# A recurrence's tanh halves on ScalarE: high 0, full 0, high 1, full 1 becomes high 0, high 1, full 0, full 1

## The chip, the core and the metric

The kernel runs on one core of a Trainium2 chip. The metric is the device time of one execution in microseconds (us). A core has TensorE (PE in the profile, with its weight loads shown apart as PEld), VectorE (DVE), ScalarE (ACT), GpSimd (POOL) and SyncE (SP), each with a queue of instructions of its own that it works through in order. They wait for one another through semaphores only.

## The reference

The input `x` is 32 batches of 512 time steps of 512 features; `cond` is 32 x 512. Two layers, each with a residual sum:

```python
ys  = cond / sqrt(512)
d   = rsqrt(einsum('bi,io->bo', ys*ys, W0*W0) + 1e-8)
x   = x + einsum('bsi,io->bso', x * ys[:, None, :], W0) * d[:, None, :]   # layer 0
xw  = einsum('ntd,dh->nth', x, Wx) + b
h_t = tanh(xw_t + h_{t-1} @ Wh)          # layer 1: 512 steps, one behind the other
x   = x + h                              # h_0 = cond
```

## The kernel before, in words

All work stands with features on the 128 partitions, in FC = 4 chunks of 128 features; a time step has B = 32 columns. The 512 steps are cut into NBLK = 32 blocks of STEPS = 16. While the recurrence works on block i, the products of layer 0 and of the input part of layer 1 (`layer0_unit`, `layer1_unit`, both through `product`, L654) are made for block i + 1, and block i + 2 is loaded, transposed and scaled. Each engine has its own program for a block (`block_body`); blocks run in a loop from block 2 to block 30. The programs of VectorE, ScalarE and GpSimd hold two blocks per turn of that loop (14 turns), that of PE one. The first blocks and the last two stand outside the loop.

A step of the recurrence goes round four engines' queues:

- PE, `step` (L693): 16 cross matmuls (L700: the low weights `wh_lo` by the high half of h), first those that need only half 0 of h, behind a wait for high half 0 (L703), then those of half 1, behind a wait for high half 1 (L710). Then 16 main matmuls (L719: the high weights `wh_hi` by the high and the low half of h), the first eight behind a wait for low half 0, the others behind one for low half 1 (L715). Then one unit of product: six matmuls of 512 columns (L659 to L661). In the last block there are no products any more; `keep_clock` (L631) puts four such matmuls there.
- VectorE: for each of the two halves of the 512 outputs `pre_high` (L468) and `pre_cross` (L475), which together make the sum `pre` from PE's results and `xw`. Then, by the step, one piece of other work: a transpose in (L437) or out (L463) or the scaling of a product of layer 0 (L446). Then `h_low` (L483) for each half.
- ScalarE, `step` (L554): for each half a tanh to fp16, the high half of h (L557), and the same tanh to fp32, the full h (L558). After them, by the step, `x1_high` (L547), `xs_high` (L540) or `xw_out` (L552).
- `h_low` waits for the full h (L482), then takes the fp16 high half from it, scaled by 1024: that is the low half of h, which the main matmuls need. It is two instructions on VectorE: the subtraction, and the read of an accumulator (`lo_max`), which raises the semaphore that PE waits for.

Every step of the four is a link of one chain: main matmuls, `pre`, tanh, low half, main matmuls of the next step. The order in each queue is written out by hand and is the same in all steps, but for the other work that a step holds. The wait on VectorE ahead of `h_low` raises a semaphore itself, so it is an instruction of its own.

Of the kernel before, what the change touches and what calls it, by code (L numbers as in the profile page):

```python
# [48 lines left out]
def i_is(value, number):  # L49

    return isinstance(value, int) and value == number


def cond_resid_kernel(nc, x, cond, w0, wx, wh, bias, out):
# [15 lines left out]
    with ExitStack() as ctx:  # L70
# [15 lines left out]
        def raw_chunks(w, k):  # L86

            return w[:, k, :].rearrange("p (q m f) -> p m q f", q=NQ, m=FC)

        def part_chunks(w, k):  # L90

            return w[:, k, :].rearrange("p (m q f) -> p m q f", q=NQ, m=FC)
# [33 lines left out]
        def xs_columns(grp):  # L126
            return xs[:, grp].rearrange("p c t b -> p c (t b)")
# [36 lines left out]
        def run_blocks(engine, block_body, pairs):  # L164


            for i in range(FIRST, LOOP_FROM):
                block_body(i, i >= 0, i >= -1, True, i % 2)
            if pairs:
                with nc.Fori(0, (LOOP_TO - LOOP_FROM) // 2, engines=[engine.engine], hint_back_edge=True) as j:  # L170
                    for parity in range(2):
                        block_body(j * 2 + (LOOP_FROM + parity), True, True, True, parity)
            else:
                with nc.Fori(LOOP_FROM, LOOP_TO, engines=[engine.engine], hint_back_edge=True) as i:
                    block_body(i, True, True, True, None)
            for i in range(LOOP_TO, NBLK):
                block_body(i, True, i + 1 < NBLK, i + 2 < NBLK, i % 2)
# [353 lines left out]
        @block.scalar  # L531
        def _(act):
            a = nc.scalar

            def xs_high(n, grp):
                act.wait_ge(xs_ready, n * NG + grp + 1)

                if grp == 0 and not i_is(n, 0):
                    act.wait_ge(z_done, n * FC)
                a.activation(xs_hi[:, :, grp * GCOLS:(grp + 1) * GCOLS], xs_columns(grp), ACT.Copy).then_inc(xs_hi_ready, 1)  # L540

            def x1_high(n, m, par):
                act.wait_ge(x1_ready, n * FC + m + 1)

                if m == 0 and not i_is(n, 0):
                    act.wait_ge(xw_done, n * FC)
                a.activation(x1_hi[:, m, :], x1[:, par, m, :], ACT.Copy).then_inc(x1_hi_ready, 1)  # L547

            def xw_out(n, m, par):

                act.wait_ge(xw_done, n * FC + m + 1)
                a.activation(xw[:, par, m, :], mm_ps[m][:], ACT.Identity, bias=bias_t[:, m:m + 1]).then_inc(xw_ready, 1)  # L552

            def step(n, s):  # L554
                for half in range(2):
                    act.wait_ge(pre_ready[half], n + 1)
                    a.activation(h_parts[:, HALVES[half], 0, :], pre[:, HALVES[half]], ACT.Tanh).then_inc(h_hi_ready[half], 1)  # L557
                    a.activation(h_ps[:, HALVES[half], s % (2 * GROUP), :], pre[:, HALVES[half]],  # L558
                                 ACT.Tanh).then_inc(h_ready[half], 1)

            def block_body(i, rec, prod, turn, par):
                if i_is(i, -2):

                    act.wait_ge(ys_sq_ready, 1)
                    a.activation(table_warm[:], ys_sq[:, :, 0], ACT.Sqrt)
                    act.wait_ge(w0_in, NQ * 16)
                    for k in range(FC):
                        a.activation(part_chunks(w0_hi, k), raw_chunks(w0_raw, k), ACT.Copy).then_inc(w0_hi_ready, 1)
                    for grp in range(NG):
                        xs_high(0, grp)  # L570
                    return
                if i_is(i, -1):

                    act.wait_ge(d_var_ready, 1)
                    a.activation(d_root[:], d_var[:], ACT.Sqrt).then_inc(d_root_ready, 1)

                    act.wait_ge(wx_in, NQ * 16)
                    for k in range(FC):
                        a.activation(part_chunks(wx_hi, k), raw_chunks(wx_raw, k), ACT.Copy).then_inc(wx_hi_ready, 1)
                    act.wait_ge(wh_in, NQ * 16)  # L580
                    for k in range(FC):
                        a.activation(part_chunks(wh_cols, k), raw_chunks(wh_raw, k), ACT.Copy).then_inc(wh_cols_ready, 1)

                    act.wait_ge(bias_in, NQ * 16)
                    a.activation(table_warm[:], bias_t[:], ACT.Tanh)
                    for m in range(FC):
                        x1_high(0, m, 0)
                    for grp in range(NG):
                        xs_high(1, grp)
                    for m in range(FC):  # L590
                        xw_out(0, m, 0)
                    return
                for s in range(STEPS):
                    if rec:
                        step(i * STEPS + s, s)
                    if prod:
                        if s in X1_HIGH_AT:
                            x1_high(i + 1, X1_HIGH_AT[s], 1 - par)
                    if turn and s in XS_HIGH_AT:
                        xs_high(i + 2, XS_HIGH_AT[s])  # L600
                    if prod and s in XW_OUT_AT:
                        xw_out(i + 1, XW_OUT_AT[s], 1 - par)

            with nc.allow_non_contiguous_dma(reason="512 values of the bias, once"):
                bias_quarters = bias.rearrange("(q c f) -> q f c", q=NQ, c=FC)
                for q in range(NQ):
                    act.dma_start(bias_t[q * SQ:(q + 1) * SQ], bias_quarters[q]).then_inc(bias_in, 16)
            run_blocks(act, block_body, True)
# [162 lines left out]
```

## Time and profile before

| | |
|---|---|
| median of 3 runs | 1287.27 us (1285.12 to 1290.18) |
| span of the profiled execution | 1287.5 us |
| PE busy | 1258.5 us, 98% |
| DVE busy | 979.4 us, 76% |
| POOL busy | 654.4 us, 51% |
| ACT busy | 569.8 us, 44% |
| chain that ended last | PE 91%, DVE 4%, issue 3%, ACT 1% |

The span runs from the first to the last instruction of one profiled execution; it stands 0.2 us above the median of the timed runs. A row of the timeline gives the start in us from the span's start, the duration, the engine, the line of the kernel, the operation, and what it writes and reads; in brackets stands how long the engine had been idle before and what ended that. "issue" is time in which the engine waited for nothing that the profile shows. Matmuls are pipelined, so the start of a weight load says more on when PE came to a piece of work than the end of a matmul.

### The profile page before, as it was taken

The numbers are of one execution on the slowest core, as the hardware profiler recorded it, in microseconds if no ns is written. First come the engines' busy times: TensorE is split into PE (matmuls) and PEld (weight loads), VectorE is DVE, ScalarE is ACT, GpSimd is POOL, SyncE is SP. The second block draws the span as 40 slices with busy tenths as digits, with TensorE's granted clock in tenths as the row PEclk, the third lists the DMA queues.
The fourth block names the chain that finished last, engine by engine and source line by source line (L and its number), as shares of the span: only waits on it lengthen the run. The fifth ranks groups of instructions, "written<-read, shape, count | busy, mean of one in ns | idle before, by whom it ended". The sixth has DMA issues, their size and how long they took to land.

```text
span 1287.5 us, 52205 instructions
## 1 busy us (share of the span) xinstructions
PE 1258.5 (98%) x19692; PEld 1019.6 (79%) x19692; DVE 979.4 (76%) x4775; ACT 569.8 (44%) x2449; POOL 654.4 (51%) x513
## 2 busy tenths in 40 slices
PE   9699999999999999999999999999999999999987
PEld 7588888887878888888878888888787888878875
DVE  6677777787777778777778777777877777877756
ACT  3244444443444444444444444444444444444432
POOL 3654554565455465455555545546554545654410
PEclk8799999999999999999999999999999999999999
DMA  8103222221222221222221122222022222212102
GB/s 166 33 3 67 68 52 64 65 45 38 65 66 49 66 65 24 59 65 52 63 66 43 40 66 66 50 65 65 22 61 66 53 62 65 47 35 65 35 19 51
DMA packets 139819, 71.43 MB, mean 55 GB/s; under 512 B 6976, under 2 KB 138176, under 8 KB 139712
## 3 DMA queue, kind: packets, MB, share of 16 engines
q1 hardware_dynamic: 139136, 70.35, 24.4%
q14 instruction: 82, 0.67, 0.2%
q8 instruction: 25, 0.41, 0.1%
q10 hardware_dynamic: 576, 0.00, 0.0%
HBM read 36.77 MB, written 33.55 MB: 55 GB/s over the span
## 4 chain that ended last, share of the span: by engine, by line
PE 91%; DVE 4%; issue 3%; ACT 1%; POOL 1%; DMA 0%; DVEq 0%; SPq 0%; POOLq 0%
PE mm_ps L659 20%; PE rec_ps L719 19%; PE mm_ps L661 17%; PE mm_ps L660 17%; PE rec_ps L700 16%; PE mm_ps L631 1%; DVE pre_hi L468 1%; ACT h_parts L557 1%; DVE pre L475 0%; DMA w_raw<-in_L_cond_weight_dram 0%; DVE h_parts L483 0%; PE h_ps L650 0%; POOL x L267 0%; DVE x L349 0%; DVE xs L358 0%
## 5 line engine op out<-in xcount | busy, mean ns | idle before, releaser
L557 ACT ACTIVATE h_parts<-pre 128x64 f16<-128x64 f32 x1024 | 254.9, 249 | 659.0 <-DVE pre L475 659.0
L468 DVE SCALAR_TENSOR_TENSOR pre_hi<-rec_ps,wh_down,xw 128x64 f32<-128x64 f32 x1024 | 243.6, 279 | 208.2 <-PE rec_ps L719 201.3
L700 PEld LDWEIGHTS rec_ps<-h_parts,wh_lo 128*128 128x128 f16 x8192 | 240.5, 96 | 146.6 <-issue 128.3
L719 PE MATMUL rec_ps<-h_parts,wh_hi 128*128 128x64 f16 x8192 | 326.3, 193 | 2.6 <-DVE lo_max L483 2.6
L267 POOL TENSOR_TENSOR x<-zd,x_t 128x512 f32<-128x512 f32 x128 | 164.5, 1285 | 294.0 <-DVE zd L446 286.6
L700 PE MATMUL rec_ps<-h_parts,wh_lo 128*128 128x32 f16 x8192 | 292.1, 177 | 5.9 <-ACT h_parts L557 4.9
L719 PEld LDWEIGHTS rec_ps<-h_parts,wh_hi 128*128 128x128 f16 x8192 | 272.7, 97 | 4.8 <-DVE lo_max L483 2.8
L483 DVE CUSTOM_DVE_ANT_1 h_parts<-h_ps,h_parts 128x64 f16<-128x64 f32 x1024 | 204.3, 214 | 69.5 <-ACT h_ps L558 55.6
L475 DVE SCALAR_TENSOR_TENSOR pre<-rec_ps,wh_down_lo,pre_hi 128x64 f32<-128x64 f32 x1024 | 238.9, 275 | 0.0
L659 PE MATMUL mm_ps<-x_hi,wx_lo 128*128 128x512 f32 x512 | 223.5, 437 | 9.9 <-DVE wx_lo L416 8.6
L272 POOL TENSOR_TENSOR x_lo<-x,x_hi 128x512 fp32r<-128x512 f32 x124 | 159.8, 1289 | 142.7 <-ACT x_hi L547 142.7
L659 PE MATMUL mm_ps<-xs_hi,w_lo 128*128 128x512 f32 x512 | 221.5, 433 | 0.0
L558 ACT ACTIVATE h_ps<-pre 128x64 f32<-128x64 f32 x1024 | 214.1, 209 | 0.0
L261 POOL TENSOR_TENSOR xs_lo<-xs,xs_hi 128x512 fp32r<-128x512 f32 x127 | 169.5, 1336 | 75.3 <-ACT xs_hi L540 75.3
L661 PE MATMUL mm_ps<-x_lo,wx_hi 128*128 128x512 f32 x512 | 203.0, 396 | 0.0
L661 PE MATMUL mm_ps<-xs_lo,w_hi 128*128 128x512 f32 x512 | 201.7, 394 | 0.0
L660 PE MATMUL mm_ps<-x_hi,wx_hi 128*128 128x512 f32 x512 | 201.2, 393 | 0.0
L660 PE MATMUL mm_ps<-xs_hi,w_hi 128*128 128x512 f32 x512 | 199.7, 390 | 0.0
L255 POOL TENSOR_TENSOR xs<-x_t,ys_t 128x512 f32<-128x512 f32 x124 | 160.8, 1296 | 48.9 <-DVE x_t L437 48.9
L659 PEld LDWEIGHTS mm_ps<-x_hi,wx_lo 128*128 128x128 f32 x512 | 97.6, 191 | 22.2 <-DVE wx_lo L416 9.0
L661 PEld LDWEIGHTS mm_ps<-x_lo,wx_hi 128*128 128x128 f32 x512 | 96.9, 189 | 21.6
L661 PEld LDWEIGHTS mm_ps<-xs_lo,w_hi 128*128 128x128 f32 x512 | 96.0, 188 | 21.4
(64 smaller groups left out, 1126.9 us busy)
## 6 DMA issues: line engine op xcount, KB each, us to landing
x_rows<-in_x_dram SPq DMA_DIRECT2D x128, 256.0 KB, 5.2
out_dram<-y_rows SPq DMA_DIRECT2D x256, 128.0 KB, 2.5
w_raw<-in_L_cond_weight_dram SPq DMA_DIRECT2D x4, 256.0 KB, 4.7
wx_raw<-in_L_cond_Wx_dram SPq DMA_DIRECT2D x4, 256.0 KB, 8.6
wh_raw<-in_L_cond_Wh_dram SPq DMA_DIRECT2D x4, 256.0 KB, 10.6
bias_t<-in_L_cond_b_dram ACTq DMA_DIRECT2D x4, 0.5 KB, 2.0
cond_rows<-in_cond_dram SPq DMA_DIRECT2D x4, 16.0 KB, 1.8
```

The lines of the kernel that those rows point to most:

```text
L261: g.tensor_tensor(xs_lo[:, :, cols], xs_columns(grp), xs_hi[:, :, cols].bitcast(FP32), ALU.subtract).then_inc(xs_lo_ready, 1)
L267: g.tensor_tensor(x1[:, par, m, :], zd[:, m % 2, :], x_t[:, par, m].rearrange("p t b -> p (t b)"), ALU.add).then_inc(x1_ready, 1)
L468: v.scalar_tensor_tensor(out=pre_hi[:, HALVES[half]], in0=rec_ps[half][:, :, 0, 0:B], scalar=wh_down[:], in1=xw[:, par, HALVES[half], s * ...
L475: v.scalar_tensor_tensor(out=pre[:, HALVES[half]], in0=rec_ps[half][:, :, 1, 0:B], scalar=wh_down_lo[:], in1=pre_hi[:, HALVES[half]], op0= ...
L483: v.tensor_tensor_reduce(out=h_parts[:, HALVES[half], 1, :], in0=h_ps[:, HALVES[half], s % (2 * GROUP), :], in1=h_parts[:, HALVES[half], 0 ...
L557: a.activation(h_parts[:, HALVES[half], 0, :], pre[:, HALVES[half]], ACT.Tanh).then_inc(h_hi_ready[half], 1)
L558: a.activation(h_ps[:, HALVES[half], s % (2 * GROUP), :], pre[:, HALVES[half]], ACT.Tanh).then_inc(h_ready[half], 1)
L659: mm(mm_ps[m][:], w_l[:, k, cols(m)], v_h[:, k, :], start=(k == 0), stop=False)
L660: mm(mm_ps[m][:], w_h[:, k, cols(m)], v_h[:, k, :], start=False, stop=False)
L661: last = mm(mm_ps[m][:], w_h[:, k, cols(m)], v_l[:, k, :], start=False, stop=(k == FC - 1))
L700: mm(rec_ps[half][:, m % 2, 1, 0:B], wh_lo[:, k, cols(m)], h_parts[:, k, 0, :], start=(m % 2 == 0 and k == 0), stop=False, skip_group_chec ...
L719: last = mm(rec_ps[half][:, m % 2, :, 0:B], wh_hi[:, k, cols(m)], h_parts[:, k, :, :], start=False, stop=(m % 2 == 1 and k == FC - 1), ski ...
```

## The change

In ScalarE's part of a step, both fp16 tanh halves are issued first, then both fp32 tanh halves. The wait for the second half of `pre` moves up with the second fp16 tanh. The four instructions, their operands and the semaphores that they raise stay the same.

```diff
@@ -555,6 +555,7 @@
                 for half in range(2):
                     act.wait_ge(pre_ready[half], n + 1)
                     a.activation(h_parts[:, HALVES[half], 0, :], pre[:, HALVES[half]], ACT.Tanh).then_inc(h_hi_ready[half], 1)
+                for half in range(2):
                     a.activation(h_ps[:, HALVES[half], s % (2 * GROUP), :], pre[:, HALVES[half]],
                                  ACT.Tanh).then_inc(h_ready[half], 1)
```

## Rows read from the trace of the kernel before

**Rows 1.** Busy times of PE, and all engines over the stretch of whole steps
```profile
PE 1258.5 (98%) x19692; PEld 1019.6 (79%) x19692; DVE 979.4 (76%) x4775; ACT 569.8 (44%) x2449; POOL 654.4 (51%) x513
...
core 0: us, PE busy (x) PEld busy (x) DVE busy (x) ACT busy (x) POOL busy (x), PEclk, DMA share, GB/s
62.00:1232.00 1170.00, 1162.51 (x18665) 942.97 (x18664) 900.52 (x4531) 534.62 (x2326) 620.29 (x488) 1.00 0.24 54
```

**Rows 2.** Timeline of one ordinary step: start, duration, engine, line, operation
```profile
599.63 0.28 DVE L475 SCALAR_TENSOR_TENSOR pre<-rec_ps,wh_down_lo,pre_hi 128x64 f32<-128x64 f32 x1
...
599.82 0.28 DVE L475 SCALAR_TENSOR_TENSOR pre<-rec_ps,wh_down_lo,pre_hi 128x64 f32<-128x64 f32 x1
599.94 0.26 ACT L557 ACTIVATE h_parts<-pre 128x64 f16<-128x64 f32 x1 [1.50 <-DVE pre L475]
600.10 0.21 ACT L558 ACTIVATE h_ps<-pre 128x64 f32<-128x64 f32 x1
600.25 0.24 ACT L557 ACTIVATE h_parts<-pre 128x64 f16<-128x64 f32 x1
600.39 0.21 ACT L558 ACTIVATE h_ps<-pre 128x64 f32<-128x64 f32 x1
600.49 0.23 DVE L483 CUSTOM_DVE_ANT_1 h_parts<-h_ps,h_parts 128x64 f16<-128x64 f32 x1 [0.39 <-ACT h_ps L558]
600.64 0.08 DVE L483 DVE_READ_ACCUMULATOR2_ANT lo_max<- 128x1 f32 x1
...
600.93 0.08 DVE L483 DVE_READ_ACCUMULATOR2_ANT lo_max<- 128x1 f32 x1
601.02 0.53 PEld L719 LDWEIGHTS rec_ps<-h_parts,wh_hi 128*128 128x128 f16 x16
601.47 0.19 PEld L659 LDWEIGHTS mm_ps<-xs_hi,w_lo 128*128 128x128 f32 x1
```

**Rows 3.** Timeline of a step in which VectorE transposes ahead of h_low
```profile
604.63 0.26 ACT L557 ACTIVATE h_parts<-pre 128x64 f16<-128x64 f32 x1 [1.68 <-DVE pre L475]
...
605.33 0.18 DVE L483 CUSTOM_DVE_ANT_1 h_parts<-h_ps,h_parts 128x64 f16<-128x64 f32 x1
605.45 0.08 DVE L483 DVE_READ_ACCUMULATOR2_ANT lo_max<- 128x1 f32 x1
605.47 0.23 DVE L483 CUSTOM_DVE_ANT_1 h_parts<-h_ps,h_parts 128x64 f16<-128x64 f32 x1
```

**Rows 4.** Timeline at VectorE's stalls: the first, one in the loop, the last
```profile
92.83 0.23 DVE L483 CUSTOM_DVE_ANT_1 h_parts<-h_ps,h_parts 128x64 f16<-128x64 f32 x1 [0.15 <-issue]
...
621.03 0.26 ACT L557 ACTIVATE h_parts<-pre 128x64 f16<-128x64 f32 x1 [1.13 <-DVE pre L475]
...
621.74 0.18 DVE L483 CUSTOM_DVE_ANT_1 h_parts<-h_ps,h_parts 128x64 f16<-128x64 f32 x1
622.02 0.08 DVE L483 DVE_READ_ACCUMULATOR2_ANT lo_max<- 128x1 f32 x1
...
1256.26 0.26 ACT L557 ACTIVATE h_parts<-pre 128x64 f16<-128x64 f32 x1 [1.50 <-DVE pre L475]
...
1256.81 0.23 DVE L483 CUSTOM_DVE_ANT_1 h_parts<-h_ps,h_parts 128x64 f16<-128x64 f32 x1 [0.39 <-ACT h_ps L558]
1257.24 0.08 DVE L483 DVE_READ_ACCUMULATOR2_ANT lo_max<- 128x1 f32 x1 [0.21 <-issue]
...
1257.58 0.08 DVE L483 DVE_READ_ACCUMULATOR2_ANT lo_max<- 128x1 f32 x1
...
1257.94 0.76 PEld L631 LDWEIGHTS mm_ps<-xs_hi,w_hi 128*128 128x128 f32 x4
```

**Rows 5.** The chain in order of time: start, us, what; issue at loop turns
```profile
215.42 0.90 issue
...
1127.89 1.04 issue
```

**Rows 6.** Timeline of a step of the last block
```profile
1254.80 0.08 DVE L483 DVE_READ_ACCUMULATOR2_ANT lo_max<- 128x1 f32 x1
1254.94 0.58 PEld L719 LDWEIGHTS rec_ps<-h_parts,wh_hi 128*128 128x128 f16 x16
...
1255.44 0.76 PEld L631 LDWEIGHTS mm_ps<-xs_hi,w_hi 128*128 128x128 f32 x4
```

## The prediction, made before the changed kernel ran

> **What bounds the kernel now.** I read the busy shares first, then one ordinary step in order of time, then the steps that don't look like it. TensorE (PE) is busy for 98% of the span, and for 1162.5 of 1170 us in the stretch of whole steps, at a granted clock of 1.00 [rows 1]. So a step lasts as long as PE's own queue: 16 cross matmuls (L700), 16 main matmuls (L719), six of a product. ScalarE and VectorE only have to deliver in time. The question of this change is therefore how much time each delivery has in hand, and whether there are steps that have none.
>
> Count from a step's first tanh, 599.94 in the ordinary step [rows 2]. Today: high 0 at 0, full 0 at 0.16, high 1 at 0.31, full 1 at 0.45. VectorE starts the low half 0 (L483) at 0.55, that is 0.39 behind the start of full 0, and the read of its accumulator, the instruction that releases PE, stands at 0.70; the second read stands at 0.99. PE comes to its first main weight load at 601.02, which is 1.08 (402 steps are like it: 1.06 to 1.09, a dozen 1.02), and leaves the main matmuls at 601.47, which is 1.53. How long PE needs after the read is seen where PE does wait: read at 1254.80, weight load at 1254.94, 0.14 [rows 6]. So the first low half is deliverable at 0.84 and wanted at 1.08: 0.24 in hand. The second is deliverable at 1.13 and wanted half of 0.45 later than the first, at 1.30: 0.17 in hand.
>
> **The change part by part.** No instruction is added or removed, and ScalarE's waits stay two a step. What moves is full 0, behind high 1 and thus behind the wait for pre 1; full 1 hardly moves; high 1 moves forward.
>
> *High 1.* The second pre starts 0.19 after the first (599.82 against 599.63), and high 0 starts 0.31 after the first pre [rows 2]. With the same lag high 1 starts at 0.20 instead of 0.31. In an ordinary step that buys nothing: PE doesn't wait for it.
>
> *Full 0.* The trace has no high 1 that waited, so its follower is bounded by the two pitches that it has: 0.16 behind a tanh that waited (599.94 to 600.10), 0.14 behind one that didn't (600.25 to 600.39) [rows 2]. I take 0.16, since high 1 will wait: full 0 at 0.36, bounds 0.34 and, if high 1 were to start no earlier than today's 0.31, 0.45. Full 1 follows at 0.50. Everything ScalarE does after that starts 0.05 later, in front of an idle time of 1.50 us that it had before this step's first tanh [rows 2]; that costs nothing.
>
> *Low halves.* Low 0 starts at 0.36 + 0.39 = 0.75, reads at 0.90 (+0.15) and releases PE at 1.04. Low 1 comes right behind, 0.02 to 0.03 after the read as in a step in which VectorE was busy (605.45 to 605.47 [rows 3]): start 0.93, read 1.08, release 1.22 against 1.30. So in ordinary steps, whose weight load stands at 1.06 to 1.09, PE still isn't late: cost 0, with only some 0.03 in hand on the first half and 0.08 on the second. The steps in which VectorE transposes or scales between pre and low 0 start it at 0.70 today (604.63 to 605.33 [rows 3]); they move to 0.75 and come out the same. VectorE's sum behind the low halves ends 0.09 later; in the ordinary step it has an idle time of 0.24 before the next pre_hi on which the cost can vanish.
>
> The steps that do have a price are those in which PE already waits for the low half.
>
> (a) *Stalls of VectorE's own queue: 31 steps*, first at 92.83, last at 1257.24 [rows 4], two in each turn of the 32-step loop, always at the same step. Between the low half and its read (the first time just ahead of the low half) VectorE waits for nothing but issue. The read then stands at 0.99 (621.03 to 622.02) or 0.98 (1256.26 to 1257.24) after the first tanh, instead of 0.70 to 0.82, and the next weight load follows the second read by 0.36 (1257.58 to 1257.94). These steps are bound by the low half today. Does the stall end at a fixed time, or a fixed time after VectorE passed its wait for full 0? In the one at 621 VectorE is busy until 0.70, in the one at 1256 low 0 starts at 0.55 and the read comes 0.43 behind; the read is equally late in both. In both the wait for full 0 was released at the same time, before which VectorE's queue couldn't go on. So I take the stall to start there and to move with full 0: 0.36 - 0.16 = 0.20 each, 31 x 0.20 = 6.0 us (rounded down for the first, whose stall lies ahead of low 0). Bounds: 0 (the stall ends at a time set earlier) to 0.20.
>
> By the Trainium skill, "Runtime: NRT & Kernel Launch", section "Instruction fetch mechanics", engines get their instructions in blocks of 256, the next one fetched while the current one runs, and the cost of crossing into the next is mostly hidden. Here the read that stands at 0.98 says that it isn't hidden where the engine behind it waits. If crossing were a transfer already under way, as that page has it, the price of (a) would be 0 and the sum 5.
>
> (b) *First steps behind a loop turn: 14.* Each turn costs issue time on the chain, from 215.42 to 1127.89 (13 such pieces [rows 5]), and the very first step is like them. PE is then out of work, starts as soon as high 0 is there, and is held by the low half, as in the last block: read at 0.70, load at 0.84, next load at 0.70 + 0.64 = 1.34 [rows 6]. After: 1.04 + 0.45 = 1.49. 14 x 0.15 = 2.1.
>
> (c) *The turn itself.* VectorE can't turn before it has passed the wait for full 1, 0.05 later: 13 x 0.05 = 0.7.
>
> (d) *The last block*, where PE has four fill matmuls a step instead of six: 10 plain steps at 0.15 = 1.5, and 4 in which VectorE transposes, between 0 and 0.15, taken at 0.08 = 0.3. The last step's tail: 0.1.
>
> High 1's earlier arrival helps the cross matmuls of (b) and (d), but the low half ends last there. **Sum:** 6.0 + 2.1 + 0.7 + 1.5 + 0.3 + 0.1 = 10.7, on a span of 1287.5: 1298.2. The median of the runs is 0.2 below that span, so I predict **1298 us**, 0.8% slower.
>
> **The rivals.** *Not slower by what can be measured: the stalls don't move.* If the stall's end is set ahead of the wait for full 0, the read stays at 0.98, since the new 0.90 is earlier, and (a) is worth 0. Left is 4.7: **1292**. For it: the read at 0.98 twice, in steps with very different VectorE work. Against: the stall at 92.83 lies one instruction earlier and ends earlier too, as one would expect of a stall that starts where the queue stands; and the step at 1256 follows steps of another length than that at 621, so an end fixed by something several steps back should differ.
>
> *Much slower: ordinary steps become bound by the low half.* It decides at full 0 = 1.07 - 0.39 - 0.15 - 0.14 = 0.39, only 0.03 beyond the 0.36 taken. At the upper bound of 0.45 PE would wait 0.06 in each of some 400 ordinary steps, 24 to 26 us, and (a) to (d) would rise to some 18: **1330**. Just past the point, at 0.40, it is some 4 to 6 us on top of the forecast. For it: the margin is thin. Against: each piece of the sum is a lag that repeats to within 0.01 in the trace.
>
> *Faster.* There would have to be a wait of PE for high 1 that isn't followed by one for the low half; I found none.
>
> **How the numbers follow.** Forecast 0.55 (1295 to 1301), stalls that don't move 0.27 (1291 to 1294), ordinary steps bound 0.14 (1302 to 1330), faster 0.04. The range 1291 to 1306 leaves out the upper part of the third case and the last, and some of the edges. This kernel's measurement can tell about 0.5% (6.4 us) from no change: slower 0.69, same 0.27, faster 0.04.
>
> **What would show it.** In the trace after: high 1 at 0.20, full 0 at 0.36, low 0 at 0.75, read at 0.90, with PE's weight load still at 1.07 and steps of 2.35 us: the ordinary steps are right. A weight load at read + 0.14 in them: the third case. In the 31 stall steps the read at 1.17 and a step longer by 0.2 confirm (a), a read at 0.98 refutes it. In the last block, steps of 2.31 instead of 2.16. I am wrong altogether if full 0 doesn't come later, or if ScalarE's order changes the time at which the first tanh starts.

## The result, and the profile after

| | before | after |
|---|---|---|
| median of 6 runs each, taken together | 1288.0 us (1285.1 to 1291.1) | 1302.0 us (1296.5 to 1303.6) |
| ratio, 95% interval | | 1.0091 (1.0063 to 1.0118) |
| span of the profiled execution | 1287.5 us | 1299.2 us |
| setup: span's start to the first tanh | 66.3 us | 67.7 us |
| first tanh to last tanh (512 steps) | 1214.3 us | 1224.5 us |
| chain that ended last | PE 91%, DVE 4% | PE 83%, DVE 9% |

The change costs 0.9%. In the profiled executions it is 11.7 us, of which 10.2 lie between the first and the last tanh, where the sum had 10.6, with 0.1 more behind the last one. The page after, busy times and the engines' shares of the chain; DVE's higher busy time is not more work, since its 4775 instructions are the same ones as in [rows 1]:

```profile
PE 1263.7 (97%) x19692; PEld 1020.3 (79%) x19692; DVE 1025.5 (79%) x4775; ACT 593.6 (46%) x2449; POOL 653.2 (50%) x513
...
PE 83%; DVE 9%; issue 4%; ACT 2%; POOL 1%; DMA 0%; DVEq 0%; SPq 0%; ACTq 0%; POOLq 0%
```

**An ordinary step after** (timeline; it answers to [rows 2]; "x2" merges two neighbours of one kind, with the duration of both):

```profile
605.65 0.45 ACT L557 ACTIVATE h_parts<-pre 128x64 f16<-128x64 f32 x2 [1.59 <-DVE pre L475]
606.01 0.35 ACT L559 ACTIVATE h_ps<-pre 128x64 f32<-128x64 f32 x2
606.40 0.23 DVE L483 CUSTOM_DVE_ANT_1 h_parts<-h_ps,h_parts 128x64 f16<-128x64 f32 x1 [0.58 <-ACT h_ps L559]
606.54 0.08 DVE L483 DVE_READ_ACCUMULATOR2_ANT lo_max<- 128x1 f32 x1
606.62 0.23 DVE L483 CUSTOM_DVE_ANT_1 h_parts<-h_ps,h_parts 128x64 f16<-128x64 f32 x1
606.73 0.53 PEld L720 LDWEIGHTS rec_ps<-h_parts,wh_hi 128*128 128x128 f16 x16
...
607.18 0.19 PEld L660 LDWEIGHTS mm_ps<-xs_hi,w_lo 128*128 128x128 f32 x1
```

Counted from 605.65, full 0 starts at 0.36, low 0 at 0.75, its read at 0.89, PE's main weight load at 1.08 and the product's at 1.53, the last two as in [rows 2]. Low 0 is 0.2 later here, and PE doesn't wait for it: ordinary steps last 2.34 us in both kernels. The read comes that much later in 98 ordinary steps; in 334 others VectorE did other work ahead of low 0 already, and there it comes 0.07 to 0.08 later.

**A stall step after** (it answers to the second part of [rows 4]):

```profile
626.75 0.45 ACT L557 ACTIVATE h_parts<-pre 128x64 f16<-128x64 f32 x2 [1.07 <-DVE pre L475]
...
627.49 0.23 DVE L483 CUSTOM_DVE_ANT_1 h_parts<-h_ps,h_parts 128x64 f16<-128x64 f32 x1
627.92 0.08 DVE L483 DVE_READ_ACCUMULATOR2_ANT lo_max<- 128x1 f32 x1 [0.21 <-issue]
628.06 0.63 PEld L720 LDWEIGHTS rec_ps<-h_parts,wh_hi 128*128 128x128 f16 x16 [0.17 <-DVE lo_max L483]
...
628.62 0.19 PEld L660 LDWEIGHTS mm_ps<-x_hi,wx_lo 128*128 128x128 f32 x1
```

A gap stands at the same place, between low half and read, but it is longer: low 0 starts only 0.03 later (0.74 instead of 0.71), while the read is at 1.17 where it was at 0.99. PE, 0.14 behind the read, now idles, and the profile names the low half as what it waits for. In the view of who waited for whom (us in total, times, longest) this is new after:

```profile
PEld rec_ps L720 <- DVE lo_max L483: 15.4, 60, 2.7
...
DVE lo_max L483 <- issue: 6.2, 30, 0.2
```

where before had:

```profile
PEld rec_ps L719 <- DVE lo_max L483: 2.8, 2, 2.5
...
DVE lo_max L483 <- issue: 0.2, 1, 0.2
```

Before, VectorE was busy in these steps until shortly ahead of the read, and the 0.10 us between low half and read in [rows 4] carry no bracket; now they are 0.20 and have one, 30 times.

**A step of the last block after** (it answers to [rows 6]): read 0.89 behind the first tanh, load 0.14 behind the read, next load 0.45 behind that, at 1.48.

```profile
1261.92 0.45 ACT L557 ACTIVATE h_parts<-pre 128x64 f16<-128x64 f32 x2 [1.59 <-DVE pre L475]
...
1262.81 0.08 DVE L483 DVE_READ_ACCUMULATOR2_ANT lo_max<- 128x1 f32 x1
...
1262.95 0.52 PEld L720 LDWEIGHTS rec_ps<-h_parts,wh_hi 128*128 128x128 f16 x16 [0.26 <-DVE lo_max L483]
...
1263.40 0.19 PEld L632 LDWEIGHTS mm_ps<-xs_hi,w_hi 128*128 128x128 f32 x1
```

**The loop turns after** (chain in order of time; they answer to [rows 5]) are pieces of the same size:

```profile
218.05 1.00 issue
...
1136.90 0.99 issue
```

### The profile page after: what moved, and what is told of

It is laid out like the page before. It is cut to its first block, busy times and chain, and to the rows that moved or that the text cites. A ratio compares the mean times of both kernels' runs of the same rounds, so it can differ in the third digit from the quotient of the medians.

```text
span 1299.2 us, 52205 instructions
## 1 busy us (share of the span) xinstructions
PE 1263.7 (97%) x19692; PEld 1020.3 (79%) x19692; DVE 1025.5 (79%) x4775; ACT 593.6 (46%) x2449; POOL 653.2 (50%) x513
## 4 chain that ended last, share of the span: by engine, by line
PE 83%; DVE 9%; issue 4%; ACT 2%; POOL 1%; DMA 0%; DVEq 0%; SPq 0%; ACTq 0%; POOLq 0%
PE rec_ps L720 19%; PE mm_ps L660 19%; PE mm_ps L662 16%; PE mm_ps L661 16%; PE rec_ps L701 14%; DVE pre_hi L468 3%; DVE pre L475 1%; ACT h_parts L557 1%; DVE h_parts L483 1%; DVE y_rows L463 1%; DVE zd L446 1%; DVE lo_max L483 1%; ACT h_ps L559 0%; DMA w_raw<-in_L_cond_weight_dram 0%; PE h_ps L651 0%
## 5 line engine op out<-in xcount | busy, mean ns | idle before, releaser
L557 ACT ACTIVATE h_parts<-pre 128x64 f16<-128x64 f32 x1024 | 229.9, 257 | 646.9 <-DVE pre L475 646.9
L483 DVE CUSTOM_DVE_ANT_1 h_parts<-h_ps,h_parts 128x64 f16<-128x64 f32 x1024 | 230.3, 225 | 89.1 <-ACT h_ps L559 82.6
L559 ACT ACTIVATE h_ps<-pre 128x64 f32<-128x64 f32 x1024 | 181.9, 209 | 0.0
## 6 DMA issues: line engine op xcount, KB each, us to landing
wh_raw<-in_L_cond_Wh_dram SPq DMA_DIRECT2D x4, 256.0 KB, 10.6
```

What stands on the lines that cost most here:

```text
L483: v.tensor_tensor_reduce(out=h_parts[:, HALVES[half], 1, :], in0=h_ps[:, HALVES[half], s % (2 * GROUP), :], in1=h_parts[:, HALVES[half], 0 ...
```

## The experiments

All edits but the memsets are of ScalarE's `step`. For each run the ratio to the kernel before, with its 95% interval, stands beside "first to last", the time from first to last tanh in its trace (before: 1214.3 us).

**1. New order in the stall steps only.** These are step 10 of even and step 4 of odd blocks. The theory has the stall's end move with full 0, the rival has it fixed.

```diff
-            def step(n, s):
-                for half in range(2):
+            def step(n, s, grouped):
+                def high(half):
                     act.wait_ge(pre_ready[half], n + 1)
                     a.activation(h_parts[:, HALVES[half], 0, :], ...
+                def full(half):
                     a.activation(h_ps[:, HALVES[half], s % (2 * GROUP), :], ...
+                for f, half in ((high, 0), (high, 1), (full, 0), (full, 1)) if grouped else ((high, 0), (full, 0), (high, 1), (full, 1)):
+                    f(half)
...
-                        step(i * STEPS + s, s)
+                        step(i * STEPS + s, s, s == (10, 4)[par])
```

> The new order (high 0, high 1, full 0, full 1) in one step of each block only, the one at which VectorE's queue stalls (step 10 of even blocks, step 4 of odd ones: 32 steps, 29 of which have the stall), the old order in the other 480 steps. Theory (the stall starts behind VectorE's wait for full 0 and moves with it): each of the 29 is longer by 0.19 us, +5.5 us or +0.4%. Rival (the cost is spread over all steps as a small loss of each): 32/512 of the whole, +0.7 us, not to be told from the kernel before.

Measured: 1294.3 us, 1.0038 (1.0023 to 1.0052); first to last 1218.1. One stall step of it:

```profile
625.30 0.45 ACT L557 ACTIVATE h_parts<-pre 128x64 f16<-128x64 f32 x2 [1.12 <-DVE pre L475]
...
626.48 0.08 DVE L483 DVE_READ_ACCUMULATOR2_ANT lo_max<- 128x1 f32 x1 [0.21 <-issue]
...
627.99 0.26 ACT L557 ACTIVATE h_parts<-pre 128x64 f16<-128x64 f32 x1 [1.98 <-DVE pre L475]
```

Read at 1.18, step 2.69 us instead of 2.50; all other steps are as before. That the order of a single step out of 16 brings this, with everything ahead of it unchanged, refutes a fixed end. The stall steps are 5.6 us longer together; the trace shows 3.7 in all, because its loop turns came out shorter (3.10 us on the mean of 13 against 3.26), which scatters from run to run.

**2. New order in the ordinary steps only:** not in first steps, stall steps or the last block (with the `step` of experiment 1).

```diff
-                        step(i * STEPS + s, s)
+                        step(i * STEPS + s, s, s not in (0, (10, 4)[par]) and not (
+                            i_is(i, NBLK - 1) or (i_is(i, 0) and s == 11) or (i_is(i, 1) and s == 6)))
```

> The new order everywhere but in the stall steps, in the first step of each block, and in the last block, which keep the old one. Theory (ordinary steps hide the later low half): +0.7 us at most from the loop turns, within the noise of the kernel before; the read of the accumulator at 0.89 us after the first tanh and PE's weight load still at 1.07 in ordinary steps. Rival (spread over all steps): nearly the whole cost of the change, +9 us or +0.7%.

Measured: 1291.8 us, 1.0016 (1.0003 to 1.0029); first to last 1217.0, of which one loop turn that took 1.3 us longer than before's. Another 0.8 us lie in the first steps of the odd blocks, although these have the old order here (see the missed term below). Some 430 steps have the new order, with the read at 0.89, and still last 2.34 us. The wait for the low half is as small as before the change:

```profile
PEld rec_ps L725 <- DVE lo_max L483: 3.0, 2, 2.7
```

So the ordinary steps hide the later low half, as forecast, and but for those 0.8 us are not where the 0.9% comes from.

**3. New order in first steps and the last block only** (with the same `step`).

```diff
-                        step(i * STEPS + s, s)
+                        step(i * STEPS + s, s, s == 0 or i_is(i, NBLK - 1))
```

> The new order only in the first step of each block and in the whole last block, the old one elsewhere. Theory: 14 first steps behind a loop turn longer by 0.14, the other first steps by 0.05, the last block by 1.9 us (among it 0.19 for its one stall step): +4.6 us, +0.35%. Rival (all of the cost sits in the stalls): +0.2 us.

Measured: 1291.1 us, 1.0030 (1.0013 to 1.0046); first to last 1216.4. First steps behind a turn last 2.296 us instead of 2.159, the last block 34.83 us instead of 32.99; its loop turns again were shorter (3.11). The other first steps, expected 0.05 longer, hardly change (2.30 us instead of 2.29). PE's waits for the low half are 28:

```profile
PEld rec_ps L724 <- DVE lo_max L483: 9.5, 28, 2.4
```

The three parts add up to the whole within what the runs can tell, which is about 0.15 either way for each part: 0.38 + 0.16 + 0.30 = 0.84% of the 0.91%.

**4. Full 1 ahead of full 0:** how much margin does an ordinary step have left?

```diff
+                for half in (1, 0):
                     a.activation(h_ps[:, HALVES[half], s % (2 * GROUP), :], pre[:, HALVES[half]],
```

> High 0, high 1, full 1, full 0 in every step: full 0 starts at 0.50 us after the first tanh instead of 0.36. It measures the margin of the ordinary steps. Theory (the low half of an ordinary step reaches PE 0.03 to 0.04 us before it is wanted in the changed kernel): the read at 1.04, PE's weight load at 1.18 instead of 1.07, some 400 ordinary steps longer by 0.11 each, 45 us, and the steps that wait anyway by 0.15 more each, 9 us: 1355 us, +5%. Rival (the margin is larger than worked out, since PE's wait is not at the weight load): ordinary steps stay at 2.345 and the whole is below +2%.

Measured: 1346.7 us, 1.0458 (1.0428 to 1.0488); first to last 1273.7. An ordinary step:

```profile
623.25 0.45 ACT L557 ACTIVATE h_parts<-pre 128x64 f16<-128x64 f32 x2 [1.73 <-DVE pre L475]
...
624.14 0.23 DVE L483 CUSTOM_DVE_ANT_1 h_parts<-h_ps,h_parts 128x64 f16<-128x64 f32 x1 [0.73 <-ACT h_ps L559]
624.29 0.08 DVE L483 DVE_READ_ACCUMULATOR2_ANT lo_max<- 128x1 f32 x1
624.42 0.52 PEld L720 LDWEIGHTS rec_ps<-h_parts,wh_hi 128*128 128x128 f16 x16
```

Full 0 is at 0.50 now, the read at 1.04, the load 0.13 to 0.14 behind it at 1.17, and each ordinary step lasts 2.44 us instead of 2.34. Of 0.14 more delay 0.10 came through, so 0.04 to 0.05 were in hand. The mechanism of the second rival is real; the change itself just doesn't reach the point where it sets in. The stall steps fit too: with full 0 at 0.16, 0.36 and 0.50 (before, after, here) the read of step 10 stands at 0.99, 1.18 and 1.33, each time 0.82 to 0.83 behind full 0.

**5. Stalls moved, in either order.** Two memsets of one column on VectorE, in step 1 of even blocks, put every later instruction of a loop turn two places further back in its queue.

```diff
+        pad_t = sb("pad_t", [P, 8])
...
+                        if s == 1 and par == 0:
+                            for k in range(2):
+                                v.memset(pad_t[:, k:k + 1], 0.0)
```

> The old order, and two one-column memsets on VectorE in step 1 of each even block, to move the place of the stall two instructions up in VectorE's queue, from between the low half and its read to ahead of the wait for full 0, where VectorE's queue has to wait anyway. Theory (the stall belongs to a place in the queue): the stall steps get as short as the others, 31 x 0.15 = 4.7 us faster than the kernel before, -0.36%. Rival (the stall belongs to the step's own work, or is a matter of time and not of place): no change, the reads at 0.98 stay.

> The new order with the same two memsets. Theory: the stall steps, 2.69 us each after the change, become 2.35, 31 x 0.34 = 10.5 us less than the changed kernel, about 1288 + 10.5 - 10.5: level with the kernel before, and 4 to 5 us slower than the old order with the stall moved (loop turns, first steps and last block). Rival (the stall does not move): +0.9% as the change itself.

Measured, old order: 1282.5 us, 0.9950 (0.9931 to 0.9970); first to last 1208.3. New order: 1290.2 us, 1.0011 (0.9994 to 1.0027); first to last 1213.3. The stalls did move. That of step 10 no longer shows; that of step 20 of a turn stands ahead of the scaling, and thus ahead of the wait for full 0; a third shows in step 29. Old order, steps 20 and 29:

```profile
641.40 0.26 ACT L562 ACTIVATE h_parts<-pre 128x64 f16<-128x64 f32 x1 [1.12 <-DVE pre L476]
...
641.77 0.69 DVE L447 TENSOR_TENSOR zd<-mm_ps,d_t 128x512 f32<-128x512 f32 x1 [0.20 <-issue]
642.38 0.21 DVE L484 CUSTOM_DVE_ANT_1 h_parts<-h_ps,h_parts 128x64 f16<-128x64 f32 x1
...
662.66 0.26 ACT L562 ACTIVATE h_parts<-pre 128x64 f16<-128x64 f32 x1 [1.07 <-DVE pre L476]
...
663.84 0.23 DVE L484 CUSTOM_DVE_ANT_1 h_parts<-h_ps,h_parts 128x64 f16<-128x64 f32 x1 [0.28 <-issue]
```

New order:

```profile
645.87 0.45 ACT L562 ACTIVATE h_parts<-pre 128x64 f16<-128x64 f32 x2 [1.07 <-DVE pre L476]
...
646.23 0.69 DVE L447 TENSOR_TENSOR zd<-mm_ps,d_t 128x512 f32<-128x512 f32 x1 [0.20 <-issue]
646.84 0.21 DVE L484 CUSTOM_DVE_ANT_1 h_parts<-h_ps,h_parts 128x64 f16<-128x64 f32 x1
...
667.14 0.45 ACT L562 ACTIVATE h_parts<-pre 128x64 f16<-128x64 f32 x2 [1.03 <-DVE pre L476]
...
668.51 0.22 DVE L484 CUSTOM_DVE_ANT_1 h_parts<-h_ps,h_parts 128x64 f16<-128x64 f32 x1 [0.40 <-issue]
```

In step 20 the stall lies ahead of the wait and ends at the same time in both orders: scaling at 0.36 or 0.37, low 0 at 0.97 or 0.98. In step 29 it lies behind the wait, between the halves, and low 1 goes from 1.18 to 1.37, as much later as full 0 is (full 1 is only 0.05 later). That is the anchor, seen from both sides: **a stall behind a wait moves with the wait, one ahead of it doesn't.** The gain of the old order wasn't what I had expected, though. One stall went (step 10), one only changed its place within its step (step 20), and a new one came up (step 29); the 6 us are loop turns (2.99 us instead of 3.26, 3.4 us in 13, though experiments 1 and 3 had 2.0 of this without any memset) and code outside the loop (3.1 us). The new order is level with the kernel before, as forecast; it is slower than the old order by 7.9 us by the ratios and 5.0 by first to last, where 4 to 5 were forecast.

**6. Stalls moved further: 12 and 15 memsets, in either order.**

```diff
-                            for k in range(2):
+                            for k in range(12):
```

> The old order with 12 memsets on VectorE instead of 2 in step 1 of each even block: the three stall places of a loop turn, which with 2 stood ahead of the wait for full 0 (hidden), ahead of the scaling (+0.17) and behind the read of low half 0 (+0.16), move ten instructions further up. Theory: the step lengths that stick out change again with the place, and a place ahead of pre_hi, where VectorE waits for PE for 0.24 to 0.57 us, costs nothing; a place between pre_hi and pre costs up to 0.3. Between 1279 and 1290 us. Rival: the three steps of the run with 2 memsets stay as they are.

> The same with 15 memsets: three instructions further up still, most of the places then ahead of pre_hi or behind the second read. Theory: as for 12; whichever of the two has more places ahead of pre_hi is the faster. Between 1279 and 1290 us.

> The new order with 12 memsets on VectorE. In the old order these 12 left no stall in sight and no issue time at the loop turn (first steps behind a turn are then ordinary: PE's cross matmuls at 0.63 instead of 0.31). Theory (the change costs only where PE waits for the low half already): what is left is the last block, +1.9 us, and at most 0.02 to 0.05 in each first step of a block, 0.5 us: 1.5 to 2.5 us more than the old order with 12 memsets, 0.988 to 0.991 of the kernel before. Rival (the change costs its 0.9% in any setting): 0.9975 of the kernel before.

> The same with 15 memsets: 1.5 to 2.5 us more than the old order with 15, which stood at 0.9907 of the kernel before: 0.992 to 0.993. Rival: 0.9995.

| memsets | order | median | ratio, 95% interval | first to last |
|---|---|---|---|---|
| 12 | old | 1273.2 us | 0.9887 (0.9862 to 0.9912) | 1198.1 us |
| 15 | old | 1275.3 us | 0.9907 (0.9882 to 0.9933) | 1199.1 us |
| 12 | new | 1280.6 us | 0.9943 (0.9930 to 0.9957) | 1203.3 us |
| 15 | new | 1279.8 us | 0.9941 (0.9927 to 0.9955) | 1205.8 us |

Twelve one-column memsets make the old order 1.1% faster: this beats both kernels, and with 12 as with 15 the old order lies below the 1279 to 1290 us that I expected. The page with 12 has this chain:

```profile
PE 95%; DVE 2%; issue 1%; POOL 1%; DMA 0%; ACT 0%; SPq 0%; DVEq 0%; POOLq 0%
```

The 13 pieces of issue of [rows 5], 15.0 us together, are gone from its chain in order of time. The long ones that are left lie outside the loop, the last of them here:

```profile
1202.31 1.39 issue
```

A turn in before's timeline, VectorE's second read of the last step and the next sum:

```profile
671.56 0.08 DVE L483 DVE_READ_ACCUMULATOR2_ANT lo_max<- 128x1 f32 x1
673.16 0.47 DVE L468 SCALAR_TENSOR_TENSOR pre_hi<-rec_ps,wh_down,xw 128x64 f32<-128x64 f32 x2 [1.52 <-PE rec_ps L719]
```

And with 12 memsets, the first sum behind a turn:

```profile
590.08 0.47 DVE L469 SCALAR_TENSOR_TENSOR pre_hi<-rec_ps,wh_down,xw 128x64 f32<-128x64 f32 x2 [0.61 <-PE rec_ps L724]
```

VectorE's idle time ahead of the first sum is 0.61 us instead of 1.52, and the step that holds the turn lasts 2.39 us instead of 3.26.

The pages show what else is different. They list the packets, megabytes and share of each DMA queue, and queue 14, of the kind "instruction", has this line before, after and with two memsets:

```profile
q14 instruction: 82, 0.67, 0.2%
```

and this one with 12 or 15, in either order:

```profile
q14 instruction: 16, 0.13, 0.0%
```

The page doesn't say whose instructions these are, but between old order and old order with memsets only VectorE's program differs. In the traces of before and after the queue moves five packets of 8192 bytes in each loop turn: one starts 0.5 to 1.3 us behind the late read of each stall step (all 31 in both), and three stand around the turn. With 12 or 15 memsets there is none between 200 and 1200 us, and the stalls of steps 10 and 20 and the long turns are gone with them. So stalls and long turns belong together with transfers of instructions. The stall isn't the landing of such a packet, which starts only behind it. Nor has every stall one close behind: that of step 29 with two memsets has its next packet 2 to 4 us later in 12 turns of 13, and the short stall named below, at step 27, has none.

With the stalls of steps 10 and 20 gone the change still costs 4.4 to 7.2 us by the ratios (0.34 and 0.56% of 1288) and 5.3 to 6.8 by first to last, instead of 11.7 and 10.2. So 3.4 to 7.3 us go with the stalls, around the 6.0 that the stall steps show by themselves. What is left is more than the 1.5 to 2.5 us that I expected of these two pairs. Most of it lies in the last block (1.8 us), in the first steps of all blocks (0.05 each, some 1.5 in 31), in a stall that is left at step 27 of a turn and becomes visible only in the new order (2.34 to 2.40 us, some 0.9 in all turns), and, with 15 memsets, in the code behind the loop (1.6).

## Why the prediction was right, and where it was off

The sign, the mechanism and its places were right: forecast 1298 us and 0.8% slower, measured 1302.0 and 0.91%. Term by term, from the traces of before and after:

| term | forecast | measured |
|---|---|---|
| (a) 31 stall steps | 31 x 0.20, 6.0 | 31 x 0.19, 6.0 |
| (b) 14 first steps behind a turn | 14 x 0.15, 2.1 | 14 x 0.137, 1.9 |
| (c) 13 turns | 13 x 0.05, 0.7 | not seen: 3.26 to 3.23 us on the mean, each from 2.7 to 3.6 |
| (d) last block without its stall step | 1.8 | 1.7 |
| first steps of the odd blocks | none | 15 x 0.05, 0.7 |
| ordinary steps | 0 | 0 (2.34 us in both) |

That the sum comes so near is in part luck: the 0.7 of (c) doesn't show, and 0.7 that I had missed stands in its place.

- **The positions held.** High 1 at 0.20, full 0 at 0.36, full 1 at 0.50, low 0 at 0.74, read at 0.89, PE's load at 1.07: each within 0.01 of the one worked out. High 1 did wait, and its follower came 0.16 behind it, the value I took of the two pitches. *Low 1* was mis-sized: it starts 0.08 behind the read of low 0, not 0.02 to 0.03, so at 0.97 instead of 0.93, and its read is at 1.12. I read 0.08 in hand on that half; in ordinary steps the 0.04 more cost nothing, but in the step ahead of a block's first product the second half has less in hand (the missed term).
- **(a)** rested on an argument that experiments 1, 4 and 5 now show from more than one side. By the Trainium skill, "Runtime: NRT & Kernel Launch", section "Instruction fetch mechanics", the next block of instructions is fetched while the current one runs, and crossing into it is mostly hidden. The trace agrees that something is fetched, since a packet of the instruction queue follows each of these stalls; that the stall itself is the crossing, no run here shows. If it is, the rows differ from the page: the stall isn't hidden, and it starts over with the wait ahead of it (read from 0.99 to 1.17) instead of having run out beforehand.
- **(c)** can't be told from a turn's own scatter of about 0.2 us each way. With 12 memsets, where a turn's scatter is below 0.02 us, the step with the turn grows by 0.02 (2.39 to 2.41). For the turns of the two kernels it is open, not refuted.
- **The missed term:** I looked for steps in which PE is late only behind the turn of the loop. VectorE's and ScalarE's programs hold two blocks a turn, and the first step of the second one is 0.05 longer as well (2.29 to 2.34 us). In the step ahead of it PE's next product starts 0.06 later behind the main weights (0.52 instead of 0.46). Before:

```profile
633.98 0.53 PEld L719 LDWEIGHTS rec_ps<-h_parts,wh_hi 128*128 128x128 f16 x16
...
634.44 0.19 PEld L659 LDWEIGHTS mm_ps<-xs_hi,w_lo 128*128 128x128 f32 x1
```

  and after:

```profile
639.89 0.53 PEld L720 LDWEIGHTS rec_ps<-h_parts,wh_hi 128*128 128x128 f16 x16
...
640.41 0.19 PEld L660 LDWEIGHTS mm_ps<-xs_hi,w_lo 128*128 128x128 f32 x1
```

  What holds PE there is the second low half. Ahead of a block's first product PE's queue has waits and register instructions of its own (`layer0_unit`, L667 to L672 of the kernel before). The first recorded one of them starts 0.156 us behind VectorE's second read in both kernels, in each of 14 blocks to within 0.01: 1.15 us after the first tanh behind a read at 0.99, and 1.28 behind one at 1.12. The last ends at 1.41 and at 1.53, and the product's weight load starts at 1.52 and at 1.58. So the product doesn't wait for these instructions before, and stands right behind them after; of the 0.13 us by which the second read is later, 0.06 come through. Experiments 2 and 3 agree: with the new order in the step ahead alone the first step lasts 2.34 us, with the new order in the first step alone 2.30. The step of the prediction that missed this is the second half's slack, read once in an ordinary step and taken for all.
- **ScalarE's other work** starts 0.05 later, and no cost of it shows, as forecast.
- **The median** stands 4.0 above the forecast although the terms fit. The forecast put the median 0.2 below a span of 1298.2. The span came out at 1299.2 (0.5 less in the steps, 1.4 more in setup), and the median 2.8 above it. Of these, 1.8 are no effect of the change: in every run that has both on record the time is 1.8 to 1.9 us above the span. So the trace of before is that of a run of some 1289.3 us (an estimate, span and 1.8), slower than the median, and the 0.2 that the forecast took off had the wrong sign. The other 1.0 is scatter: the profiled run took 1301.0 us, and the six runs of after spread from 1296.5 to 1303.6. The ratio, 11.7 us of 1288, is nearer to the terms than the medians' difference of 14.0.
- **The rivals.** "The stalls don't move" fell with experiment 1. "Ordinary steps become bound" wasn't reached, but the margin of 0.03 that the prediction read is 0.04 to 0.05 by experiment 4, where 0.14 us more delay took the time from 1302.0 to 1346.7. "Faster" has nothing for it in any run of the new order beside the old one with equal memsets.

## What to carry to other kernels

Where one engine is the bound, work out for each delivery when it is wanted and when it comes, step by step: a low half that came 0.07 to 0.19 us later cost nothing in over 400 steps, and 0.07 to 0.19 us in each of the 60 or so that had no slack. Look for the steps that differ from the ordinary one first (a stall, a loop turn, a step with other waits in the queue, the last block without fill), since they price the edit. And a stall of an engine's own queue is worth a try of its own: moving the instructions around it was worth more here than the order of the work.

## What the runs showed of the hardware

- **Where instructions stand in a queue has a price of its own.** Two memsets in 32 steps on VectorE moved its stalls to other steps, 12 made them and the loop turn's extra 0.9 us disappear (1288.7 to 1273.2 us in the same runs), 15 did nearly the same. VectorE's queue got longer by 192 instructions in the whole run and the kernel shorter by 1.1%. The Trainium skill, "Runtime: NRT & Kernel Launch", section "Instruction fetch mechanics", says that a taken branch to a block which isn't at hand forces a fetch before execution goes on. The trace agrees as far as it goes: three packets of the instruction queue stand around each of the turns that cost 0.9 us more, and none around those that don't. Why a queue that is longer by 12 instructions does without them no run shows.
- **The setup's clock rises at another time in each run.** PE is busy without a break from 48 us in all of them, with the granted clock at 0.50, the lower of its two levels (1.2 GHz). It then goes to 1.00 (2.4 GHz) and stays there through the whole loop. It rises at about 53.8 us in before's trace, 57.6 in after's and 65.7 with 12 memsets in the new order, although nothing in PE's queue differs up to there. Windows of before (us, busy time of PE, clock, DMA share, GB/s):

```profile
50.00:52.00 2.00, 2.00 (x7) 0.50 0.81 221
52.00:54.00 2.00, 2.00 (x10) 0.56 1.20 224
54.00:56.00 2.00, 2.00 (x14) 1.00 0.40 68
```

  and of the new order with 12 memsets:

```profile
64.00:66.00 2.00, 2.00 (x7) 0.57 0.00 0
66.00:68.00 2.00, 2.00 (x11) 1.00 0.00 0
```

  The first tanh comes at 66.3, 67.7 and 71.4 us with it. That is 5.1 us between two kernels from the setup alone, as much as most edits here are worth; first to last tanh leaves it out. In the twelve traces the rise lies between 51.2 and 65.7 us and the first tanh between 64.2 and 71.4, about half a microsecond later for each one that the rise is later. After's 1.4 us in setup go with a rise 3.8 us later than before's.
